# Gated cross-attention with a LoRA FFN on eight cores: key products placed ahead of the query transposes, filler matmuls in the early waits, and two weight loads issued from ScalarE

## The chip, the cores and the metric

The kernel runs on all 8 cores of one Trainium2 chip. Each core computes two of the sixteen batches, with its own copy of every weight, and no core talks to another. The metric is the device time in microseconds of the slowest core, from the start to the end of one execution; the median of several runs is quoted. TensorE has two clock levels here, 1.2 and 2.4 GHz, and the profile gives the granted clock as a share of the higher one.

## What is computed

Inputs are a token stream x (16 × 256 × 256), a context of the same shape, a key mask and two scalar gates. Cut to its core, the reference is:

```python
def xattn(x, context, mask):                  # 16 heads of 64
    q = x @ Wq; k, v = split(context @ Wkv)
    sim = clip(where(mask, (q @ k.T) * DH ** -0.5, -max), -5, 5)
    return (softmax(sim) @ v) @ Wo + bo

def ffn(x):                                   # top-1 of 8 experts
    top1 = argmax(softmax(x @ gate_W.T + gate_b))
    base = x @ wi_W.T + wi_b
    lora = (x @ lora_A[top1].T) @ lora_B[top1].T
    return relu(base + lora) @ wo_W.T + wo_b

x = x + tanh(g_xattn) * xattn(layernorm(x), ctx, mask)
x = x + tanh(g_ffn) * ffn(layernorm(x))
```

## The kernel before

Every engine runs a list of steps written out by hand, one table for each engine (TENSOR_ORDER, SCALAR_ORDER, VECTOR_ORDER, GPSIMD_ORDER and SYNC_ORDER). A step is a name, a batch (0 or 1) and a part: "k 0.1" is the second of four groups of keys of batch 0. An engine takes its steps strictly in the order of its table and waits on semaphores ahead of each; nothing overtakes.

Precision is kept by splitting each fp32 operand in two fp32r parts: ScalarE writes the rounded part (`w_hi`, lines 507 and 522), VectorE or GpSimd subtracts to get the rest (`w_lo`, lines 742 and 458), and TensorE multiplies hi·hi, lo·hi and hi·lo (`three`, lines 594 to 596). So a weight piece becomes usable in three steps on three engines: its DMA lands, "hi:wk 0.0" runs on ScalarE, "lo:wk 0.0" on VectorE or GpSimd. The same pair follows each product of TensorE: "k" on ScalarE copies the result out of PSUM as kT_hi, "k" on VectorE makes kT_lo, and that second step also frees the PSUM bank. The products q, k, v and the transposes xT take turns on two banks (g_ps), in the order of TENSOR_ORDER.

The stages of batch 0 are: x is normalised on VectorE (x_stats, with the power of -0.5 on GpSimd as x_rstd, then x_norm) and transposed on TensorE (xT, line 602); the context arrives transposed and is split (ctx); q and k are 12 matmuls of 128 × 256 for each group of four heads, v 6 matmuls of 128 × 512 for 128 keys and half the heads; scores takes q and k of a head pair into s_ps; clip on VectorE applies the mask bounds (line 852, bounds set once at line 843 from rows_in, the "smalls" load); probs makes exp on ScalarE in two forms (lines 522, 523) and the rest on GpSimd (line 483); apply multiplies with v (o_ps); den and norm divide; wo, x2 and the FFN steps follow. Batch 1 is interleaved.

SyncE issues every load. The weights of the first stages come in pieces of 256 KB (Wq, Wk, four each) and 512 KB (Wv, Wo, two each), issued without waits in the order of SYNC_ORDER, except that "x 1.0" waits for the transposes of batch 0 to have read x_in. Ahead of its table TensorE runs 11 matmuls of the identity with itself (line 610) that feed nothing:

```python
pe.wait_ge(ident_ready, 1)
for _ in range(WARM_UP):
    pe.matmul(g_ps[0][:, 0:128], ident[:, :], ident[:, :], start=True, stop=True)
for what, b, k in TENSOR:
    ps = bank(what, b, k) if (what, b, k) in bank_of else None
    if what != "apply":
        wait_bank(pe, what, b, k)
```

In the rows below, g_ps with wk is a key product, g_ps with wq a query product, g_ps with wv a value product, o_ps an apply.

Of the kernel before, what the change touches and what calls it, by code (L numbers as in the profile page):

```python
# [24 lines left out]

SCALAR_ORDER = (
# [46 lines left out]
def gated_cross_attention_and_lora_ffn(nc, x, ctxT, small, Wq, Wk, Wv, Wo, gateA, wiT, woT, lora_rows, out):  # L73
# [30 lines left out]
    with ExitStack() as ctx:  # L104
# [486 lines left out]
        def _(pe):  # L591
# [19 lines left out]
            for what, b, k in TENSOR:  # L611
                ps = bank(what, b, k) if (what, b, k) in bank_of else None
                if what != "apply":
                    wait_bank(pe, what, b, k)
# [373 lines left out]
```

## Time and profile before

| | us |
|---|---|
| median of 3 runs (139.86 to 140.71) | 139.94 |
| the profiled execution, whole time | 141.3 |
| the profiled execution, span of its slowest core (core 1) | 139.5 |
| spans of the eight cores | 136.5 to 139.5 |
| TensorE busy on core 1 | 124.8 |
| VectorE, ScalarE, GpSimd busy on core 1 | 100.7, 85.0, 76.2 |

The profile is of one execution. Its span runs from the first to the last instruction of a core; the whole time is 1.8 us longer. Times in the rows are microseconds from the start of the core's own span. Busy time of an engine can hold waits between matmuls that the records don't show, and durations of matmuls overlap: a row's start minus the next row's start is the pace.

### The profile page before, as it was taken

To read this page: it belongs to the slowest core of one execution; us is meant where nothing else is said; L and a number is where in the kernel's file an instruction comes from. 1 tells how busy PE (TensorE), PEld (TensorE's weight loads), DVE (VectorE), ACT (ScalarE), POOL (GpSimd) and SP (SyncE) were. 2 spreads that over 40 slices of the span, in tenths; PEclk is the share of its full clock that TensorE was granted. 3 is DMA by queue.
4 is the path that set the end of the run, shared out by engine and by line. 5 is a ranking of instruction groups with operands and counts; after the bars stand their busy time and mean duration, and the time that the engine had idled before them with its cause. 6 is when DMAs were issued, how large, how long until landed. Compare 5 with 4: busy or idle time off the path is not lost.

```text
span 139.5 us, 2637 instructions; the slowest of 8 cores (136.5 to 139.5 us)
## 1 busy us (share of the span) xinstructions
PE 124.8 (89%) x990; PEld 114.8 (82%) x990; DVE 100.7 (72%) x210; ACT 85.0 (61%) x135; POOL 76.2 (55%) x64
## 2 busy tenths in 40 slices
PE   5834998999999998999999999696959999989992
PEld 5834986798899997989999998495949998979991
DVE  0542499976899999898899998987798467341711
ACT  3137285949978999988966975769693510111600
POOL 3413455564399676899849885967982301300000
PEclk9995599999999999999999999999999999999999
DMA  4769992152900000000005200000000000110011
GB/s 136 177 202 359 337 278 108 33 193 19 362 2 0 2 0 5 0 0 0 5 9 219 75 5 0 0 0 5 2 0 0 0 5 0 38 38 0 5 38 38
DMA packets 4332, 9.39 MB, mean 67 GB/s; under 512 B 608, under 2 KB 1120, under 8 KB 4320
## 3 DMA queue, kind: packets, MB, share of 16 engines
q1 hardware_dynamic: 4320, 9.22, 20.6%
q8 instruction: 8, 0.13, 0.4%
q14 instruction: 4, 0.03, 0.1%
HBM read 8.70 MB, written 0.52 MB: 66 GB/s over the span
## 4 chain that ended last, share of the span: by engine, by line
PE 57%; POOL 12%; DVE 10%; DMA 7%; ACT 6%; issue 6%; SPq 1%; ACTq 0%; DVEq 0%; POOLq 0%
PE g_ps L594 10%; PE g_ps L596 9%; PE g_ps L595 9%; DMA w_buf<-in_Wq 7%; PE s_ps L625 6%; POOL probs_lo_part L483 5%; PE o_ps L594 5%; PE o_ps L595 4%; PE o_ps L596 4%; PE s_ps L594 3%; PE s_ps L596 3%; PE s_ps L595 3%; DVE exp_s L852 2%; POOL oT_lo L464 2%; POOL wi_lo L458 2%
## 5 line engine op out<-in xcount | busy, mean ns | idle before, releaser
L483 POOL TENSOR_TENSOR probs_lo_part<-exp_s,probs_hi_part 128x1024 fp32r<-128x1024 f32 (+1 forms) x16 | 37.7, 2361 | 14.0 <-ACT exp_s L523 14.0
L594 PE MATMUL o_ps<-probs_hi_part,v_hi 128*128 128x256 f32 x64 | 19.2, 300 | 3.2 <-POOL probs_lo_part L483 2.5
L852 DVE SCALAR_TENSOR_TENSOR exp_s<-s_ps,bound 128x1024 f32<-128x1024 f32 x16 | 19.5, 1221 | 3.1 <-PE s_ps L625 1.6
L522 ACT ACTIVATE probs_hi_part<-exp_s 128x1024 fp32r<-128x1024 f32 x16 | 16.9, 1056 | 2.6 <-DVE exp_s L852 2.5
L595 PE MATMUL o_ps<-probs_lo_part,v_hi 128*128 128x256 f32 x64 | 18.1, 282 | 0.0
L596 PE MATMUL o_ps<-probs_hi_part,v_lo 128*128 128x256 f32 x64 | 18.0, 282 | 0.0
L523 ACT ACTIVATE exp_s<-exp_s 128x1024 f32<-128x1024 f32 x16 | 16.7, 1046 | 0.0
L594 PEld LDWEIGHTS o_ps<-probs_hi_part,v_hi 128*128 128x128 f32 x64 | 12.1, 189 | 4.9 <-POOL probs_lo_part L483 3.1
L464 POOL TENSOR_TENSOR oT_lo<-o_raw,oT_hi 128x512 fp32r<-128x512 f32 x8 | 10.4, 1302 | 6.5 <-ACT oT_hi L507 6.5
L595 PEld LDWEIGHTS o_ps<-probs_lo_part,v_hi 128*128 128x128 f32 x64 | 12.2, 190 | 0.0
L596 PEld LDWEIGHTS o_ps<-probs_hi_part,v_lo 128*128 128x128 f32 x64 | 12.2, 190 | 0.0
L594 PE MATMUL g_ps<-xT_hi,wq_hi 128*128 128x256 f32 x32 | 9.9, 310 | 2.4 <-POOL wq_lo L458 1.8
L625 PE MATMUL s_ps<-qT_hi,kT_hi 64*128 64x256 f32 x64 | 10.7, 321 | 0.0
L594 PE MATMUL g_ps<-cT_hi,wk_hi 128*128 128x256 f32 x32 | 9.7, 303 | 1.2 <-DVE wk_lo L742 1.1
L594 PEld LDWEIGHTS g_ps<-xT_hi,wq_hi 128*128 128x128 f32 x32 | 6.5, 204 | 3.7 <-DVE xT_lo L742 2.1
L595 PE MATMUL g_ps<-xT_lo,wq_hi 128*128 128x256 f32 x32 | 9.5, 297 | 0.0
L596 PE MATMUL g_ps<-xT_hi,wq_lo 128*128 128x256 f32 x32 | 9.5, 296 | 0.0
L625 PE MATMUL s_ps<-qT_lo,kT_hi 64*128 64x256 f32 x64 | 9.4, 280 | 0.0
L596 PE MATMUL g_ps<-cT_hi,wk_lo 128*128 128x256 f32 x32 | 9.3, 292 | 0.0
L625 PE MATMUL s_ps<-qT_hi,kT_lo 64*128 64x256 f32 x64 | 9.3, 278 | 0.0
L594 PE MATMUL g_ps<-wf_hi,inter_hi 128*128 128x256 f32 x32 | 9.2, 289 | 0.0
L595 PE MATMUL g_ps<-cT_lo,wk_hi 128*128 128x256 f32 x32 | 9.3, 290 | 0.0
(174 smaller groups left out, 408.4 us busy)
## 6 DMA issues: line engine op xcount, KB each, us to landing
w_buf<-in_Wk SPq DMA_DIRECT2D x4, 256.0 KB, 9.0
w_buf<-in_Wv SPq DMA_DIRECT2D x2, 512.0 KB, 8.8
w_buf<-in_Wq SPq DMA_DIRECT2D x4, 256.0 KB, 9.2
w_buf<-in_Wo SPq DMA_DIRECT2D x2, 512.0 KB, 10.0
w_buf<-in_woT SPq DMA_DIRECT2D x2, 512.0 KB, 4.3
w_buf<-in_wiT SPq DMA_DIRECT2D x2, 512.0 KB, 3.9
x_in<-in_x SPq DMA_DIRECT2D x3, 256.0 KB, 2.9
c_in<-in_ctxT SPq DMA_DIRECT2D x2, 256.0 KB, 3.2
```

Of the source, the lines that this page charges most:

```text
L458: pool.tensor_tensor(w[1], buf, as_f32(w[0]), ALU.subtract).then_inc(split[name][k], 1)
L464: pool.tensor_tensor(oT[1][:, 2 * k:2 * k + 2, :], o_raw[:, s:s + 2, :], as_f32(oT[0][:, 2 * k:2 * k + 2, :]), ALU.subtract).then_inc(o_lo, 1)
L483: pool.tensor_tensor(lo, exp_s[:, k % 2, heads, :, :], as_f32(hi), ALU.subtract) \
L522: act.activation(probs[0][:, k % 2, :, :, :], c, ACT.Exp, scale=SCALE)
L523: act.activation(c, c, ACT.Exp, scale=SCALE).then_inc(exp_done, 1)
L594: pe.matmul(out_, cut_l(lhs[0]), cut_r(rhs[0]), start=start, stop=False)
L595: pe.matmul(out_, cut_l(lhs[0]), cut_r(rhs[1]), start=False, stop=False)
L596: return pe.matmul(out_, cut_l(lhs[1]), cut_r(rhs[0]), start=False, stop=stop)
L625: last = pe.matmul(s_ps[a][:, h, j, :], kT[kp][rows, slot, a, keys], qT[qp][rows, slot, a, :], start=j == 0 and n == 0, stop=j == JC - 1 a ...
L852: last = dve.scalar_tensor_tensor(exp_s[:, k % 2, :, :, :].rearrange("p h j t -> p (h j) t"), s_ps[k % 2][:, :, :, :].rearrange("p h j t - ...
```

## The change

The five tables are replaced. TensorE now takes the first key product ahead of the transposes, the second ahead of the first query product, and has seven "fill" steps of two identity matmuls each, six of them before the first query product. ScalarE issues two of the loads itself, ahead of everything else ("w:wk 0.0", "w:wq 0.0"); SyncE's table lacks them. The split of the context moves from GpSimd to VectorE, those of the first key piece and of query pieces 1 and 3 from VectorE to GpSimd, that of key piece 1 from GpSimd to VectorE. Half of "probs 0.5" moves to VectorE. From the first apply on, the tables differ in places by a step or two. The core of the diff, tables cut to their first lines:

```diff
 TENSOR_ORDER = (
-    "xT 0.0, k 0.0, q 0.0, v 0.0, k 0.1, scores 0.0, v 0.1, q 0.1, scores 0.1, v 0.2, q 0.2, k 0.2, apply 0.0, "
+    "fill 0.0, fill 0.1, fill 0.2, k 0.0, fill 0.3, fill 0.4, xT 0.0, fill 0.5, k 0.1, q 0.0, v 0.0, scores 0.0, "
+    "v 0.1, scores 0.1, q 0.1, v 0.2, q 0.2, k 0.2, apply 0.0, v 0.3, scores 0.2, scores 0.3, k 0.3, fill 0.6, "
...
 VECTOR_ORDER = (
-    "x_stats 0.0, x_stats 0.1, x_norm 0.0, lo:wk 0.0, xT 0.0, lo:wv 0.0, k 0.0, q 0.0, lo:wv 0.1, v 0.0, "
-    "lo:wq 0.1, bounds 0.0, k 0.1, clip 0.0, v 0.1, lo:wk 0.3, x_stats 1.0, q 0.1, clip 0.1, v 0.2, x_stats 1.1, "
+    "ctx 0.0, x_stats 0.0, x_stats 0.1, x_norm 0.0, lo:wk 0.1, k 0.0, xT 0.0, lo:wv 0.0, k 0.1, q 0.0, "
+    "bounds 0.0, lo:wv 0.1, clip 0.0, v 0.0, v 0.1, lo:gate 0.0, x_stats 1.0, q 0.1, v 0.2, clip 0.1, "
...
 SYNC_ORDER = (
-    "ctx 0.0, x 0.0, w:wk 0.0, w:wv 0.0, w:wq 0.0, w:wv 0.1, w:wk 0.1, w:wk 0.2, w:gate 0.0, w:wq 0.1, "
-    "x 1.0, smalls 0.0, w:wk 0.3, w:wq 0.2, w:wo 0.0, w:wq 0.3, w:wo 0.1, lora 0.0, w:wf 0.0, ctx 1.0, "
+    "ctx 0.0, x 0.0, w:wk 0.1, w:wv 0.0, w:wv 0.1, w:wk 0.2, smalls 0.0, w:wq 0.1, "
+    "w:gate 0.0, w:wq 0.2, x 1.0, w:wq 0.3, w:wo 0.0, ctx 1.0, w:wk 0.3, lora 0.0, w:wo 0.1, w:wf 0.0, w:wi 0.0, "
...
             for what, b, k in SCALAR:
                 src = bank(what, b, k) if what in FREES else None
-                if what.startswith("hi:"):
+                if what.startswith("w:"):
+                    src, buf, _, _ = PIECES[what[2:]][k]
+                    act.dma_start(buf, src).then_inc(loaded[what[2:]][k], 16)
+                elif what.startswith("hi:"):
...
             for what, b, k in TENSOR:
                 ps = bank(what, b, k) if (what, b, k) in bank_of else None
+                if what == "fill":
+                    for _ in range(2):
+                        pe.matmul(o_ps[1][:, 0, 0:128], ident[:, :], ident[:, :], start=True, stop=True)
+                    continue
```

TensorE, from the end of the 11 opening matmuls to the first matmul of the first query product. Before:

```order
L602 MATMUL g_ps<-ident,x_in 128x128 [waits x_normed]
L602 MATMUL g_ps<-ident,x_in 128x128 x3
L594 MATMUL g_ps<-cT_hi,wk_hi 128x256 [waits wk_split0,ctx_lo]
L595 MATMUL g_ps<-cT_lo,wk_hi 128x256
...
L594 MATMUL g_ps<-xT_hi,wq_hi 128x256 [waits wq_split0,xT_lo]
```

and now:

```order
L620 MATMUL o_ps<-ident 128x128 x6
L597 MATMUL g_ps<-cT_hi,wk_hi 128x256 [waits wk_split0,ctx_lo]
L598 MATMUL g_ps<-cT_lo,wk_hi 128x256
...
L620 MATMUL o_ps<-ident 128x128 x4
L605 MATMUL g_ps<-ident,x_in 128x128 [waits x_normed]
L605 MATMUL g_ps<-ident,x_in 128x128 x3
L620 MATMUL o_ps<-ident 128x128 x2
L597 MATMUL g_ps<-cT_hi,wk_hi 128x256 [waits wk_split1,ctx_lo,k_lo]
...
L597 MATMUL g_ps<-xT_hi,wq_hi 128x256 [waits wq_split0,xT_lo]
```

The transposes stand behind the first key product, the second key product ahead of the first query product, and twelve identity matmuls in between; each product's own waits are unchanged but for the bank that it takes.

ScalarE, from its start to the copy of the first query product out of PSUM (names ending in _loaded are landings, _mm ends of products). Before:

```order
L507 ACT_TABLE_LOAD
L507 ACTIVATE cT_hi<-c_in 128x512 [waits ctx_loaded]
L507 ACTIVATE wk_hi<-w_buf 128x2x256 [waits wk_loaded0]
L507 ACTIVATE wv_hi<-w_buf 128x2x512 [waits wv_loaded0]
L507 ACTIVATE wq_hi<-w_buf 128x2x256 [waits wq_loaded0]
L507 ACTIVATE xT_hi<-g_ps 128x512 [waits xT_mm]
L507 ACTIVATE kT_hi<-g_ps 128x512 [waits k_mm]
L507 ACTIVATE wk_hi<-w_buf 128x2x256 [waits wk_loaded1]
L507 ACTIVATE qT_hi<-g_ps 128x512 [waits q_mm]
```

and now:

```order
L513 DMA w_buf<-in_Wk 128x512
L513 DMA w_buf<-in_Wq 128x512
L506 ACT_TABLE_LOAD
L506 ACTIVATE cT_hi<-c_in 128x512 [waits ctx_loaded]
L506 ACTIVATE wk_hi<-w_buf 128x2x256 [waits wk_loaded0]
L506 ACTIVATE wk_hi<-w_buf 128x2x256 [waits wk_loaded1]
L506 ACTIVATE wq_hi<-w_buf 128x2x256 [waits wq_loaded0]
L506 ACTIVATE kT_hi<-g_ps 128x512 [waits k_mm]
L506 ACTIVATE xT_hi<-g_ps 128x512 [waits xT_mm]
L506 ACTIVATE wv_hi<-w_buf 128x2x512 [waits wv_loaded0]
L506 ACTIVATE kT_hi<-g_ps 128x512 [waits k_mm]
L506 ACTIVATE wv_hi<-w_buf 128x2x512 [waits wv_loaded1]
```

The two loads stand first, and the step that waits for key piece 1 stands ahead of the one for query piece 0; the first value piece stands behind both.

## Rows read from the trace of the kernel before

**Rows 1.** Spans and mean granted clock of three of the cores.

```profile
core 1: 139.5 us, clock 0.976
...
core 6: 138.5 us, clock 1.000
core 7: 136.5 us, clock 0.987
```

**Rows 2.** Busy time by stretch, core 1: stretch, its length, engines, PEclk, DMA share, GB/s.

```profile
7.00:10.50 3.50, 1.42 (x10) 1.22 (x11) 1.61 (x3) 1.23 (x2) 0.45 (x1) 0.98 0.62 203
...
14.00:17.00 3.00, 3.00 (x13) 2.96 (x14) 1.47 (x2) 0.35 (x2) 1.71 (x1) 0.50 1.05 343
...
25.00:30.00 5.00, 4.83 (x35) 3.87 (x32) 4.93 (x11) 3.77 (x6) 3.23 (x3) 1.00 0.44 157
...
40.00:60.00 20.00, 19.52 (x177) 18.13 (x177) 18.62 (x38) 18.41 (x30) 15.96 (x10) 1.00 0.01 2
```

**Rows 3.** First matmul of the first apply, cores 1, 6 and 7: start, duration.

```profile
30.39 0.28 PE L594 MATMUL o_ps<-probs_hi_part,v_hi 128*128 128x256 f32 x1
...
29.38 0.28 PE L594 MATMUL o_ps<-probs_hi_part,v_hi 128*128 128x256 f32 x1
...
27.38 0.28 PE L594 MATMUL o_ps<-probs_hi_part,v_hi 128*128 128x256 f32 x1
```

**Rows 4.** Chain that ended last, core 1, up to 30 us: start, time, what.

```profile
2.11 0.43 SPq L419
...
2.58 9.21 DMA w_buf<-in_Wq
...
12.52 1.27 POOL wq_lo L458
...
18.44 1.23 DVE wv_lo L742
19.67 0.60 DVE v_lo L742
...
21.30 1.48 DVE bound L843 x2
...
22.80 1.23 DVE exp_s L852
...
28.88 0.39 PE g_ps L594
```

**Rows 5.** TensorE, core 1: opening matmuls, transposes, one key matmul, start of query product.

```profile
1.53 5.06 PE L610 MATMUL g_ps<-ident 128*128 128x128 f32 x22 [1.53 <-POOL ident L432]
7.97 0.66 PE L602 MATMUL g_ps<-ident,x_in 128*128 128x128 f32 x4 [1.38 <-DVE x_in L760]
...
13.93 0.55 PE L594 MATMUL g_ps<-xT_hi,wq_hi 128*128 128x256 f32 x1 [1.82 <-POOL wq_lo L458]
...
16.63 0.63 PE L594 MATMUL g_ps<-wv_hi,cT_hi 128*128 128x512 f32 x1
```

**Rows 6.** Core 1: first steps on context, key piece 0, value piece 0, x; idle before, releaser.

```profile
3.46 0.63 ACT L507 ACTIVATE cT_hi<-c_in 128x512 fp32r<-128x512 f32 x1 [1.45 <-DMA c_in<-in_ctxT]
8.23 0.63 ACT L507 ACTIVATE wk_hi<-w_buf 128x512 fp32r<-128x512 f32 x1 [4.14 <-DMA w_buf<-in_Wk]
...
9.89 1.06 ACT L507 ACTIVATE wv_hi<-w_buf 128x1024 fp32r<-128x1024 f32 x1 [1.03 <-DMA w_buf<-in_Wv]
...
4.13 0.75 DVE L746 BATCH_NORM_STATS2 stats<-x_in 128x6 f32<-128x256 f32 x2 [4.13 <-DMA x_in<-in_x]
```

**Rows 7.** ScalarE's first step on value piece 0, cores 6 and 7.

```profile
10.30 1.06 ACT L507 ACTIVATE wv_hi<-w_buf 128x1024 fp32r<-128x1024 f32 x1 [2.47 <-DMA w_buf<-in_Wv]
...
9.07 1.06 ACT L507 ACTIVATE wv_hi<-w_buf 128x1024 fp32r<-128x1024 f32 x1 [1.44 <-DMA w_buf<-in_Wv]
```

**Rows 8.** ScalarE, core 1: two copies in a row.

```profile
12.35 0.58 ACT L507 ACTIVATE xT_hi<-g_ps 128x512 fp32r<-128x512 f32 x1
12.83 0.59 ACT L507 ACTIVATE kT_hi<-g_ps 128x512 fp32r<-128x512 f32 x1
```

More of the change, by code:

```diff
@@ L612, in _ @@
                 ps = bank(what, b, k) if (what, b, k) in bank_of else None
+                if what == "fill":
+                    assert TENSOR.index((what, b, k)) < TENSOR.index(("apply", 0, 1))
+                    for _ in range(2):
+                        pe.matmul(o_ps[1][:, 0, 0:128], ident[:, :], ident[:, :], start=True, stop=True)
+                    continue
                 if what != "apply":
```

62 rows, old and new, of tables (GPSIMD_ORDER, SCALAR_ORDER, SYNC_ORDER, TENSOR_ORDER) are left out of this document.

## The prediction, made before the changed kernel ran

> **What bounds the kernel now.** I read the spans of the cores first, then the first apply of each core, the busy time by stretch, the chain that ended last, and the first steps that wait for loads. The cores differ by 3 us [rows 1], and the clock doesn't sort them: core 6 has the full clock throughout and is slower than core 7. What sorts them is the start of the first apply [rows 3]. Core 1 starts it at 30.39 and has a span of 139.5, core 6 29.38 and 138.5, core 7 27.38 and 136.5: from the first apply to the end each takes 109.1 us, to a tenth. So the kernel is a start of 27 to 30 us and a body of constant length, in which TensorE is the bound (19.52 of 20 us busy, VectorE and ScalarE close behind at 18.6 and 18.4) [rows 2]. The products that TensorE does ahead of the first apply are the same twelve steps in both tables, in another order. The question is therefore when the first apply starts, and whether the body stays 109.1.
>
> The chain of core 1 tells what fills the start [rows 4]. The first query piece is issued at 2.58 and lands 9.21 later, at 11.8. Copy and split on ScalarE and GpSimd bring it to 13.8, and TensorE starts the query product at 13.93, after 1.82 idle [rows 5]. It then runs at a granted clock of 0.50, the 1.2 GHz level [rows 2]: its 12 matmuls, from 13.93 to 16.63, take 2.70 us. From 18.44 on the chain stands on VectorE, splits, bounds and clips one after the other, until the third key product can start at 28.88; VectorE is busy 4.93 of 5 us there [rows 2]. The first clip starts at 22.80, and the first apply 7.6 us later.
>
> **The unit prices.** A key product at full clock runs from 28.88 to the apply at 30.39, 1.5 us; a query product at the lower clock took 2.7. ScalarE's copies of 128x512 follow each other every 0.5 us (12.35, 12.83) [rows 8], one of a value piece takes 1.0 [rows 6]. VectorE's split of 128x512 is 0.60, of a value piece 1.23, a clip 1.23; GpSimd's split of 128x512 is 1.27 [rows 4].
>
> **The loads.** Four transfers come ahead of the first query piece: context, x, key piece 0 and value piece 0, 1.25 MB together. On core 1 they are used from 3.5, 4.1, 8.2 and 9.9 on, each time by an engine that had waited for them [rows 6]. With two queues the first four are context, x, key piece 0 and query piece 0, 1 MB, and behind them comes key piece 1. It ends at 1.25 MB in total, where value piece 0 ended before: 9.9 on core 1, 10.3 on core 6, 9.1 on core 7 [rows 6, 7]. I take these times for key piece 1. They decide, because ScalarE waits for key piece 1 ahead of query piece 0. ScalarE's own two issues, 0.47 each if they go at SyncE's pace (2.11 to 2.58) [rows 4], lie in the 1.45 us that it waited ahead of the context [rows 6] and cost nothing; with the context earlier than 3.0 they would cost what is then uncovered.
>
> The Trainium skill (DMA: Bandwidth & Descriptors, Issuing engines are not separate DMA queues) says that transfers from ScalarE and SyncE run on the same 16 DMA engines and interleave, so that a second issuing engine saves only issue time. By that rule what the second queue gains, context and x lose, which is the first rival below; if the share of 0.62 between 7 and 10.5 [rows 2] is room that one queue leaves, it is the fourth. No row shows two queues at once.
>
> **From key piece 1 to the first clip, on core 1.** Key piece 1 lands at 9.9. ScalarE copies it (to 10.4), query piece 0 (10.9) and the first keys (11.5); VectorE's split of those keys ends at 12.2 and frees the bank. Key product 1 runs from 12.3 to 13.8, query product 0 to 15.3, value product 0 to 16.8, scores, some 0.9, to 17.7. The other inputs are in time: GpSimd's split of query piece 0 at 12.2, VectorE's of xT at 12.8. ScalarE then copies key product 1 (14.3), value piece 1 (15.3) and query product 0 (15.8); VectorE splits that to 16.4, sets the bounds and splits value piece 1 (1.23) to 17.8. Scores and VectorE meet: the first clip starts at 17.8, key piece 1 plus 7.9, against 22.80 before.
>
> **From the first clip to the first apply.** The clip and one split take 1.8 us, and four products of 1.4 to 1.5 follow on TensorE (query 1, value 2, query 2, key 2), each bank being free by then: 7.6 us, as before. VectorE's split of key piece 3, its second clip and the first steps on batch 1's x move behind the split of value 2, and TensorE takes over as the bound. Sum: key piece 1 plus 15.5. For hand-offs between engines, and for GpSimd's filling of v, which now falls beside VectorE's first splits (the bounds step, two tiny instructions beside it, stretched to 1.48 [rows 4]), I add 0.4, from bounds of 0 and 1.5. First apply: 25.8 on core 1, 26.2 on core 6, 25.0 on core 7, against 30.39, 29.38 and 27.38.
>
> **The fill matmuls and the clock.** The 11 opening matmuls end at 6.6, 0.46 each [rows 5]. Six fills bring that to 9.4 at the latest, and key product 0 can't start earlier. It also needs its piece: landed by 8.2 if no later than before, plus 0.6 and 1.27 for copy and split, 10.1. So the first six fills are hidden behind that load, and if it is early they cost at most 2.8. Key product 0 ends at 11.6 at the latest, 0.7 after ScalarE could copy it. Six more fills and the transposes (0.66) lie between it and key product 1: 2.1 us at full pace, inside the wait for 12.3 if key product 0 has ended by 10.2, up to 1.4 late if not. What the fills buy is that TensorE is nowhere idle for long between 1.5 and 12, and I take it that the clock, which on core 1 fell once it had been idle on either side of the transposes, stays up: the query product at 1.5 in place of 2.7, and parts of its neighbours, 1.2 to 2.5 us. This is already in the sum, since every product stands at full clock. The seventh fill lies in the wait for the second probabilities; uncovered it costs 0.5, and I count 0.1.
>
> **The body.** After the first apply the steps left over on each engine are the same, so 109.1 should stand; single steps that move on full engines can cost or give up to 1 us, and I take 0.
>
> **Sum.** The last core is then core 6: 26.2 + 109.1 + 0.1 = 135.4, plus the 1.8 around the span (141.3 less 139.5): 137.2 for an execution like the profiled one, 4.1 less than its 141.3. That execution had a late core 1 and lay 1.4 above the median of 139.94. Cores 6 and 7 gain 3.2 and 2.4. For the median I take 3.6, between core 6 and the slowest, and get 136.3.
>
> **The rivals.**
> 1. *The second queue delays x.* If both queues share evenly, x lands between key piece 0's old time (8.2) and value piece 0's (9.9), and the reciprocal root now stands on GpSimd behind the split of key piece 0 (10.1). From x to the transposes it took 3.9 us (4.1 to 7.97) [rows 5, 6], so they come at 12.1 to 13.8, and key product 1, behind them in TensorE's order, at 13.2 to 14.9 in place of 12.3. That is 0.9 to 2.6 more; the middle gives 138.0. For it: one queue alone reaches a DMA share of 1.05 [rows 2]. Against: only 0.62 early. This is the skill's rule above, drawn to its end.
> 2. *The body gives it back.* ScalarE and VectorE are at 92% and 93% between 40 and 60 [rows 2]; a stall of one split and one copy at two places is 2.3 us: 138.6. Against: the moves there are of one or two steps.
> 3. *Slower.* ScalarE's order puts everything behind key piece 1. If the two queues share so badly that it lands 4.5 us later than I take, at 14.4, TensorE idles behind its fills, the clock falls as it did, and two products cost 1.2 more each: 14.4 + 15.9 + 2.4 = 32.7, 2.3 above 30.39: 142.2. It decides from a landing of 12.1, with the low clock. Against: no more bytes stand ahead of it than ahead of value piece 0 before.
> 4. *The second queue brings more than order.* The pieces land 2 us earlier, as the early share has room: 134.3.
>
> That the fills don't hold the clock up is inside the range: 1.2 to 2.5 less gain, 137.5 to 138.8.
>
> **How the numbers follow.** Forecast 0.60, rival 1 0.17, rival 2 0.13, rival 3 0.06, rival 4 0.04. A difference of 1% is about what a measurement of this kernel can tell from none: the bounds are 138.5 and 141.3. The forecast, rival 4, 0.12 of rival 1 and 0.05 of rival 2 lie below: 0.81 faster, 0.13 within, 0.06 slower. The range reaches from rival 4's time to a little over rival 2's, 134.3 to 138.9.
>
> **What would show it.** Right: the first query product starts near 13.8 on the late cores, with 1.5 us for its 12 matmuls; granted clock 1.00 from 7 to 20; first clip at 17 to 18, first apply at 25 to 26.5, and 109.1 from there. Wrong: key piece 1 landing after 11; TensorE idle over 2 us ahead of the query product; a body over 110; a first apply later than 27.

## The result, and the profile after

The changed kernel takes 147.41 us (median of 4 runs, 146.75 to 147.8) against 140.32 in the runs of the kernel before taken with it: ratio 1.049, 95% interval 1.042 to 1.056, so 5% slower where 136.3 us was forecast. The profiled execution took 147.05. Now and then an execution is slower at a lower granted clock on some cores (151.11 us in d1 below), and the ratios leave such executions out, so they can differ in the last digit from the quotient of the medians. Spans and clocks first, against [rows 1]:

```profile
core 0: 144.7 us, clock 0.976
core 1: 137.5 us, clock 1.000
...
core 6: 145.2 us, clock 0.976
core 7: 142.4 us, clock 0.988
```

The spread is now 8 us, and the clock sorts the cores. The first apply of cores 0, 1, 6 and 7, against [rows 3]:

```profile
32.48 0.28 PE L597 MATMUL o_ps<-probs_hi_part,v_hi 128*128 128x256 f32 x1
...
25.19 0.28 PE L597 MATMUL o_ps<-probs_hi_part,v_hi 128*128 128x256 f32 x1
...
29.89 0.28 PE L597 MATMUL o_ps<-probs_hi_part,v_hi 128*128 128x256 f32 x1
...
28.88 0.28 PE L597 MATMUL o_ps<-probs_hi_part,v_hi 128*128 128x256 f32 x1
```

Core 1 starts it 5.2 us earlier than before and yet gains only 2.0 in span. So there are two losses. On cores 1 and 4 the start went as forecast; on the other six it came at 28.9 to 32.5. And the body, 109.1 on every core before, is span less first apply: 112.3 on core 1, 113.5 on core 7, 115.3 on core 6.

**The start.** The chain of core 0, to set beside [rows 4]:

```profile
1.17 7.72 DMA x_in<-in_x
8.92 0.77 DVE stats L755 x2
...
10.30 0.71 POOL rstd L450
11.03 3.57 DVE x_in L769 x2
14.64 1.12 PE g_ps L605 x4
```

Before, the first query piece headed the chain. Now it is x, used from 8.92 (4.91 on this core before, 4.13 on core 1 [rows 6]), and behind it the normalising of x takes 3.57 us, five times its own time. What GpSimd did meanwhile on core 0:

```profile
10.96 1.26 POOL L457 TENSOR_TENSOR wq_lo<-w_buf,wq_hi 128x512 fp32r<-128x512 f32 x1
...
12.28 0.96 POOL L475 MEMSET v_hi<- 128x1024 f32 x1
13.17 0.96 POOL L476 MEMSET v_lo<- 128x1024 f32 x1
```

The root ends, GpSimd goes straight on to its split of query piece 0 and the filling of v, and VectorE's x_norm ends 0.5 after the last of them. On core 1 the same step is free, as x came early and query piece 0 had not been copied yet:

```profile
8.12 0.73 DVE L769 TENSOR_SCALAR x_in<-x_in,moments,rstd 128x256 f32<-128x256 f32 x2 [0.81 <-POOL rstd L450]
...
9.31 1.27 POOL L457 TENSOR_TENSOR wq_lo<-w_buf,wq_hi 128x512 fp32r<-128x512 f32 x1 [1.23 <-ACT wq_hi L506]
```

In the kernel before, the step took 1.66 us on all eight cores, already more than twice its own time, beside GpSimd's split of the context (6.18 to 7.45 on core 1):

```profile
6.26 1.66 DVE L760 TENSOR_SCALAR x_in<-x_in,moments,rstd 128x256 f32<-128x256 f32 x2 [0.82 <-POOL rstd L451]
```

So against the kernel before, the step lost 1.9 us. TensorE on core 0 shows what the wait costs (compare [rows 5]), and the windows of core 0 what the clock did:

```profile
14.64 1.12 PE L605 MATMUL g_ps<-ident,x_in 128*128 128x128 f32 x4 [3.99 <-DVE x_in L769]
```

```profile
14.00:18.00 4.00, 3.36 (x16) 3.36 (x17) 3.11 (x6) 1.54 (x2) 0.13 (x1) 0.50 0.33 90
18.00:22.00 4.00, 4.00 (x24) 3.73 (x23) 1.67 (x3) 2.55 (x4) 0.00 (x0) 0.77 0.96 368
```

After 3.99 us without work the granted clock is 0.50, the 1.2 GHz level, and the second key product, the first thing of weight behind it, runs at that pace. All but the last fill step had run by 10.65.

The key pieces were not late. ScalarE's first step on key piece 1, cores 1, 6 and 7, against the 9.9, 10.3 and 9.1 that were forecast:

```profile
8.08 0.63 ACT L506 ACTIVATE wk_hi<-w_buf 128x512 fp32r<-128x512 f32 x1 [2.77 <-DMA w_buf<-in_Wk]
...
7.86 0.63 ACT L506 ACTIVATE wk_hi<-w_buf 128x512 fp32r<-128x512 f32 x1 [2.42 <-DMA w_buf<-in_Wk]
...
9.23 0.63 ACT L506 ACTIVATE wk_hi<-w_buf 128x512 fp32r<-128x512 f32 x1 [1.95 <-DMA w_buf<-in_Wk]
```

**The body.** Busy time by stretch on core 1, against [rows 2]:

```profile
7.00:10.50 3.50, 3.50 (x34) 3.50 (x32) 2.30 (x7) 1.84 (x4) 1.89 (x2) 1.00 0.84 286
...
40.00:60.00 20.00, 17.66 (x150) 16.10 (x151) 19.04 (x34) 16.49 (x26) 12.61 (x8) 1.00 0.00 1
```

Early, TensorE is now full and the DMA share up from 0.62 to 0.84. But between 40 and 60 TensorE has lost 1.9 us of busy time (19.52 before), while VectorE's went up. GpSimd and VectorE on core 1 at that place, and the TensorE row behind them:

```profile
47.30 1.29 POOL L482 TENSOR_TENSOR probs_lo_part<-exp_s,probs_hi_part 128x512 fp32r<-128x512 f32 x1 [0.43 <-ACT exp_s L526]
...
48.55 2.37 POOL L457 TENSOR_TENSOR wi_lo<-w_buf,wi_hi 128x1024 fp32r<-128x1024 f32 x1
...
48.71 2.76 DVE L751 TENSOR_TENSOR probs_lo_part<-exp_s,probs_hi_part 128x512 fp32r<-128x512 f32 x1
...
51.49 0.69 DVE L751 TENSOR_TENSOR v_lo<-g_ps,v_hi 128x512 fp32r<-128x512 f32 x1
```

```profile
51.52 0.39 PE L597 MATMUL o_ps<-probs_hi_part,v_hi 128*128 128x256 f32 x1 [2.17 <-DVE probs_lo_part L751]
```

VectorE's new half of probs 0.5 started 0.16 after GpSimd's split of wi and ended 0.55 after it: 2.76 us for a step that takes 0.69 elsewhere. TensorE waits for it.

### The profile page after: what moved, and what is told of

The parts are those of the page before. It is cut to its first block, busy times and chain, and to the rows that moved or that the text cites. A ratio compares the mean times of both kernels' runs of the same rounds, so it can differ in the third digit from the quotient of the medians.

```text
span 145.2 us, 2695 instructions; the slowest of 8 cores (137.3 to 145.2 us)
## 1 busy us (share of the span) xinstructions
PE 128.2 (88%) x1018; PEld 118.7 (82%) x1018; DVE 105.5 (73%) x210; ACT 85.4 (59%) x135; POOL 76.8 (53%) x65
## 4 chain that ended last, share of the span: by engine, by line
PE 44%; DVE 25%; POOL 12%; issue 7%; DMA 7%; ACT 2%; SPq 0%; DVEq 0%; POOLq 0%
PE g_ps L597 9%; PE g_ps L598 7%; PE g_ps L599 7%; POOL probs_lo_part L482 6%; DVE exp_s L861 4%; DMA x_in<-in_x 4%; PE o_ps L597 3%; DMA x<-in_x 3%; PE s_ps L597 3%; PE s_ps L598 3%; PE s_ps L599 3%; PE s_ps L634 3%; PE o_ps L599 3%; PE o_ps L598 3%; DVE x_in L769 2%
## 5 line engine op out<-in xcount | busy, mean ns | idle before, releaser
L482 POOL TENSOR_TENSOR probs_lo_part<-exp_s,probs_hi_part 128x1024 fp32r<-128x1024 f32 (+1 forms) x16 | 36.5, 2287 | 15.4 <-ACT exp_s L526 15.4
L597 PEld LDWEIGHTS o_ps<-probs_hi_part,v_hi 128*128 128x128 f32 x64 | 12.6, 197 | 9.0 <-POOL probs_lo_part L482 5.4
L598 PE MATMUL o_ps<-probs_lo_part,v_hi 128*128 128x256 f32 x64 | 18.6, 290 | 0.0
L599 PE MATMUL o_ps<-probs_hi_part,v_lo 128*128 128x256 f32 x64 | 18.6, 290 | 0.0
L463 POOL TENSOR_TENSOR oT_lo<-o_raw,oT_hi 128x512 fp32r<-128x512 f32 x8 | 10.8, 1361 | 5.6 <-ACT oT_hi L506 5.6
L598 PEld LDWEIGHTS o_ps<-probs_lo_part,v_hi 128*128 128x128 f32 x64 | 12.7, 199 | 0.0
L599 PEld LDWEIGHTS o_ps<-probs_hi_part,v_lo 128*128 128x128 f32 x64 | 12.7, 199 | 0.0
L532 ACT ACTIVATE o_raw<-o_ps 64x256 f32<-64x256 f32 x16 | 6.1, 381 | 10.2 <-PE o_ps L599 8.5
L457 POOL TENSOR_TENSOR wq_lo<-w_buf,wq_hi 128x512 fp32r<-128x512 f32 x4 | 5.2, 1306 | 7.9 <-ACT wq_hi L506 7.9
```

What stands on the lines that cost most here:

```text
L457: pool.tensor_tensor(w[1], buf, as_f32(w[0]), ALU.subtract).then_inc(split[name][k], 1)
L463: pool.tensor_tensor(oT[1][:, 2 * k:2 * k + 2, :], o_raw[:, s:s + 2, :], as_f32(oT[0][:, 2 * k:2 * k + 2, :]), ALU.subtract).then_inc(o_lo, 1)
L482: pool.tensor_tensor(lo, exp_s[:, k % 2, heads, :, :], as_f32(hi), ALU.subtract) \
L532: act.activation(o_raw[0:64, slot, :], o_ps[k % 2][64:128, 0, :], ACT.Copy)
L597: pe.matmul(out_, cut_l(lhs[0]), cut_r(rhs[0]), start=start, stop=False)
L598: pe.matmul(out_, cut_l(lhs[0]), cut_r(rhs[1]), start=False, stop=False)
```

## The experiments

Times are medians; the ratio is to the kernel before in the same comparison, whose median lay between 139.69 and 140.34. "First apply" and "body" are read on each core as above.

**a1: GpSimd does the whole of probs 0.5.**

```diff
-    "xT 1.0, norm 0.1, q 0.3, clip 0.4, biases 0.0, k 1.0, q 1.0, clip 0.5, norm 0.2, norm 0.3, probs 0.5, "
+    "xT 1.0, norm 0.1, q 0.3, clip 0.4, biases 0.0, k 1.0, q 1.0, clip 0.5, norm 0.2, norm 0.3, "
```

> The changed kernel with one edit: 'probs 0.5' is taken out of VectorE's table, so GpSimd does both halves, as before the change. Theory A (a VectorE operation with both ends in SBUF stands still while GpSimd works on SBUF): the half took 2.76 us there in place of 0.69, beside GpSimd's lo:wi 0.0, and held up all behind it; without it the body (first apply to end of span) falls from 112.2 to about 110.4 on core 1, and the time from 147.1 to about 145.2. Theory B (the body's 3 us come from the many moved steps, or from the late residual load, and this half is cover): the body stays within 0.5 us of 112.2 and the time at 146.5 to 147.5. The start is untouched in both.

143.28 us, ratio 1.023 (1.015 to 1.030). The body is 110.2 to 110.3 on all eight cores; the start spreads as before the edit (first apply 25.6 to 30.9). Theory A. The time falls by more than 2 us: the levels of 113.5 and 115.3 are gone too, and the latest first apply is 30.9 in place of 32.5.

**b1: the same half, alone, added to the kernel before.**

```diff
-    "xT 1.0, q 0.3, norm 0.1, clip 0.4, biases 0.0, k 1.0, q 1.0, clip 0.5, norm 0.2, norm 0.3, v 1.0, clip 0.6, "
+    "xT 1.0, q 0.3, norm 0.1, clip 0.4, biases 0.0, k 1.0, q 1.0, clip 0.5, norm 0.2, norm 0.3, probs 0.5, v 1.0, clip 0.6, "
```

> The kernel before with one part of the change: 'probs 0.5' added to VectorE's table behind norm 0.3, so that the two engines do a half each. Theory A (VectorE waits out GpSimd's running operation): the half is stretched from 0.69 to 1.3 to 2.8 us, depending on what GpSimd does at that moment, and the body grows from 109.1 by 0.6 to 2; time 0.6 to 2 us above before, start unchanged. Theory B (the loss in the changed kernel belongs to its other moves): body 109.1 to 109.5, time as before.

139.92 us, ratio 0.999 (0.995 to 1.003), body 109.1 to 109.2 everywhere. Theory B's numbers, but not its reading: the half takes 0.69 us on all eight cores, because nothing of GpSimd's runs when it starts. Core 1:

```profile
50.80 1.29 POOL L483 TENSOR_TENSOR probs_lo_part<-exp_s,probs_hi_part 128x512 fp32r<-128x512 f32 x1 [0.42 <-ACT exp_s L523]
52.13 0.69 DVE L742 TENSOR_TENSOR probs_lo_part<-exp_s,probs_hi_part 128x512 fp32r<-128x512 f32 x1
```

**c4: the half stays on VectorE, the split of wi moves on GpSimd.**

```diff
-    "x_rstd 1.0, probs 0.1, probs 0.2, ctx 1.0, lo:wo 0.1, probs 0.3, o 0.0, probs 0.4, probs 0.5, lo:wi 0.0, "
-    "probs 0.6, o 0.1, probs 0.7, lo:wf 0.0, probs 1.0, probs 1.1, o 0.2, o 0.3, residual 0.0, probs 1.2, "
+    "x_rstd 1.0, probs 0.1, probs 0.2, ctx 1.0, lo:wo 0.1, probs 0.3, o 0.0, probs 0.4, probs 0.5, "
+    "probs 0.6, o 0.1, lo:wi 0.0, probs 0.7, lo:wf 0.0, probs 1.0, probs 1.1, o 0.2, o 0.3, residual 0.0, probs 1.2, "
```

> The changed kernel with GpSimd's lo:wi 0.0 moved from behind 'probs 0.5' to behind 'o 0.1'; VectorE keeps its half of probs 0.5. In the run of the kernel before with this half on VectorE the half took 0.69 us and the body stayed 109.1, so theory A now says: it is not the half but what GpSimd starts ahead of it. The half takes 0.7 here, and the body falls from 112.2 to 113.5 to about 110.2, as where GpSimd did both halves (start as in the changed kernel), time about 143.3. Rival: the split of wi only blocks another VectorE step at its new place, body above 111.5.

143.94 us, ratio 1.025 (1.019 to 1.031), body 111.0 to 111.2 on all cores. Core 2 is at the very times of core 1 above:

```profile
47.30 1.29 POOL L482 TENSOR_TENSOR probs_lo_part<-exp_s,probs_hi_part 128x512 fp32r<-128x512 f32 x1 [0.43 <-ACT exp_s L526]
...
48.71 0.69 DVE L751 TENSOR_TENSOR probs_lo_part<-exp_s,probs_hi_part 128x512 fp32r<-128x512 f32 x1
49.43 0.69 DVE L751 TENSOR_TENSOR v_lo<-g_ps,v_hi 128x512 fp32r<-128x512 f32 x1
...
56.99 2.41 POOL L457 TENSOR_TENSOR wi_lo<-w_buf,wi_hi 128x1024 fp32r<-128x1024 f32 x1
...
57.66 0.69 DVE L751 TENSOR_TENSOR v_lo<-g_ps,v_hi 128x512 fp32r<-128x512 f32 x1
```

```profile
61.77 0.39 PE L597 MATMUL o_ps<-probs_hi_part,v_hi 128*128 128x256 f32 x1 [1.56 <-POOL probs_lo_part L482]
```

That settles the half: started at the same 48.71, it takes 0.69 without the split beside it and 2.76 with it, and apply 0.5 now starts 24.2 after the first apply, 0.3 ahead of a1. My 110.2 was still wrong, since the split of 2.4 us now stands ahead of probs 0.7 and apply 0.7 waits 1.56: one wait traded for another. The last row of VectorE, which has one operand in PSUM, lies in the middle of that split and takes 0.69.

**a4: the start of the changed kernel, the body of the one before.** Each engine's new table up to about the second apply, then the old one's remaining steps. TensorE's, from the seam:

```diff
-    "apply 0.1, xT 1.0, q 0.3, scores 0.4, scores 0.5, apply 0.2, k 1.0, q 1.0, apply 0.3, v 1.0, q 1.1, "
+    "apply 0.1, scores 0.4, q 0.3, xT 1.0, scores 0.5, apply 0.2, k 1.0, q 1.0, apply 0.3, v 1.0, q 1.1, "
...
```

> The changed kernel's tables up to the second apply (on the other engines up to the step beside it), and from there on the rest in the order of the kernel before; probs 0.5 whole on GpSimd. Theory A and C (the body's loss is in the later tables): body back to 109.1 to 109.5 on every core, start as in the changed kernel, so time 147.1 less 3.1 to 6, 143 to 144. Theory D (the body is longer because of how it is entered: loads that land later, steps left undone at the first apply): body stays above 111 with the old tables too, time 145.5 or more.

141.97 us, ratio 1.018 (1.010 to 1.026). The body is 109.1 to 109.2 on all cores, with first applies from 26.0 to 32.0. So all of the body's loss is in the later tables, none in how the body is entered. That it came out 1 us under what was expected may lie in the start, whose spread differs from run to run (slowest first apply 31.99 here, 32.48 in the changed kernel).

**c3: all of the changed kernel, three edits.**

```diff
-    "apply 1.2, scores 1.4, scores 1.5, apply 1.3, x2T 0.0, v 1.3, scores 1.6, gateT 0.0, scores 1.7, gate 0.0, "
+    "apply 1.2, scores 1.4, scores 1.5, apply 1.3, x2T 0.0, v 1.3, gateT 0.0, scores 1.6, gate 0.0, scores 1.7, "
```

besides the edit of a1 and that of a3 below.

> The changed kernel with three edits: GpSimd's split of query piece 0 waits for x_norm; probs 0.5 whole on GpSimd; on TensorE 'gateT 0.0, scores 1.6, gate 0.0, scores 1.7' as before in place of 'scores 1.6, gateT 0.0, scores 1.7, gate 0.0'. The first two together should give first apply 25.9 to 26.8 and body 110.2; if the last 1.1 us of the body is the gate products standing behind scores 1.7 (VectorE's choice then ends after apply 1.4, and TensorE waits for down_s), the body is 109.2 to 109.4 and the time 137.8 to 138.1. Rival: the 1.1 us is of other moves, body stays at 110.0 or more, time 138.8.

139.04 us, ratio 0.993 (0.991 to 0.996), body 110.2 to 110.4. The rival: the place of the gate products isn't the cause of the last 1.1 us.

**d3: new tables up to apply 0.7, old ones behind.** The other tables are cut at the step beside it; the seam of TensorE's:

```diff
-    "v 1.2, apply 0.7, k 1.2, scores 1.2, scores 1.3, k 1.3, apply 1.0, q 1.3, apply 1.1, wo 0.0, wo 0.1, "
+    "v 1.2, apply 0.7, k 1.2, scores 1.2, scores 1.3, k 1.3, q 1.3, apply 1.0, apply 1.1, wo 0.0, wo 0.1, "
...
```

> The changed kernel with the mended start, probs 0.5 whole on GpSimd and no seventh fill, in its own order up to apply 0.7 and in the order of the kernel before from there on. Without the seventh fill the body of before is 108.8; c3, with it, has 110.3. If the 1.1 us arises in the tail (query product 1.3 behind apply 1.0, x2, gate, downT): body 108.9 to 109.2. If it arises in the middle (xT 1.0 ahead of q 0.3, scores 0.5 ahead of k 1.0, the split of wi): body 109.6 or more.

138.85 us, ratio 0.989 (0.983 to 0.995), body 109.4 to 109.6. The expectation says "no seventh fill", but the kernel that ran still has it ("fill 0.6" is in its table, and runs at 31.21 on core 0). So it is to be set beside bodies that have it too: 109.15 in b2 below, all in the old order, and 110.25 in c3. Of the 1.1 us, 0.35 arises ahead of apply 0.7 and 0.75 behind. It is a sum of small moves on full engines; which ones stays open.

**a2 and a3: two ways to free x_norm.** a2 moves the filling of v behind "lo:wq 0.2"; a3 makes GpSimd wait:

```diff
-    "lo:wk 0.0, x_rstd 0.0, lo:wq 0.0, ones 0.0, lo:wq 0.1, lo:wk 0.2, lo:wq 0.2, probs 0.0, lo:wq 0.3, "
+    "lo:wk 0.0, x_rstd 0.0, lo:wq 0.0, lo:wq 0.1, lo:wk 0.2, lo:wq 0.2, ones 0.0, probs 0.0, lo:wq 0.3, "
```

```diff
                     pool.wait_ge(rounded[name][k], 1)
+                    if what == "lo:wq" and k == 0:
+                        wait(pool, x_normed, 0)
```

> The changed kernel with one edit: GpSimd's filling of v ('ones 0.0') moved behind lo:wq 0.2, out of the stretch in which VectorE normalises x. Theory A: x_norm, 3.56 us on six cores, loses the part beside the fills and takes 1.7 at most; transposes and first apply come 1.8 earlier on those cores (first apply 27 to 30.7), cores 1 and 4 are unchanged, time 145.3. Theory B (x and the keys come too late from two queues, x_norm is in no chain): first apply unchanged to 0.5 us, time 147. The fills could block another VectorE step where they now stand, which would give up to 1 us back.

> The changed kernel with one added wait: GpSimd's split of query piece 0 waits for x_norm. Theory A: x_norm takes 0.7 to 0.8 on all cores, transposes come 2.8 earlier on the six late cores; the split of query piece 0 comes 0.8 later than now, beside the transposes, and isn't late. First apply 26.5 to 30, granted clock near 1.00 through the start, time 144.3 to 144.8. Theory B (late transfers alone): first apply moves by under 1 us, time 146.5 to 147.5.

a2: 144.08 us, ratio 1.030 (1.022 to 1.037); x_norm takes 1.66 to 1.74 where it still meets the split, 0.74 on two cores; first apply 26.5 to 28.5. a3: 142.83, ratio 1.020 (1.014 to 1.025); x_norm 0.73 everywhere, first apply 25.7 to 26.7 on all eight cores. Core 0:

```profile
9.13 0.73 DVE L771 TENSOR_SCALAR x_in<-x_in,moments,rstd 128x256 f32<-128x256 f32 x2 [0.82 <-POOL rstd L450]
```

Theory A, and by more than I expected: though x is still used only from 6.4 to 8.0, TensorE waits at most 0.32 us for the transposes, and the clock stays at 1.00 from 7 to 20 us on all eight cores. The start is then 0.5 to 0.7 us behind the one forecast (25.0 to 26.2). a3 also shows what lies between two levels of the body. Cores 1 and 2 wait the same 2.17 us for apply 0.5, at the same time (53.03 and 53.02). Their windows behind it:

```profile
50.00:60.00 10.00, 7.83 (x59) 7.23 (x58) 9.65 (x14) 6.18 (x11) 5.00 (x4) 0.83 0.00 0
```

```profile
50.00:60.00 10.00, 7.83 (x68) 6.81 (x67) 9.72 (x15) 7.00 (x12) 5.48 (x4) 1.00 0.00 0
```

Core 1 (first row) fell to a mean of 0.83, core 2 did not; the bodies are 113.6 and 112.3. Step by step the two are level up to apply 0.5, and core 1 is 1.5 behind at the scores after it and 1.3 at the end. The third level, near 115, was seen on single cores of the changed kernel, a2 and a3. These three cores, and no other of the three runs, have a second TensorE wait of 1.6 to 1.9 us, for GpSimd's rest of the probabilities (1.90 at 85.45 on core 6 of the changed kernel, whose chain also has a residual load of 4.62 us). It had no experiment of its own, so what causes it stays open.

**b2: mended start and old body together** (the edits of a3 and a4).

> The changed kernel's start with GpSimd's split of query piece 0 waiting for x_norm, and the rest in the order of the kernel before. If the two losses are separate and add up: first apply 25.7 to 26.7 as with the wait alone, body 109.1, spans up to 136.0, time 137.5 to 137.9, about 1.4% under before. If the body still depends on the start (theory D): body above 110, time 139 or more.

137.82 us (137.81 to 137.86), ratio 0.980 (0.975 to 0.985). The losses are separate and add up: taken from 147.41, the start mended (a3) gives 4.6 us, the body mended (a4) 5.4, and both 9.6.

```profile
core 1: 135.1 us, clock 1.000
core 2: 135.1 us, clock 1.000
core 3: 136.0 us, clock 0.998
```

First apply 25.9 to 26.8, body 109.1 to 109.2. This version beats both kernels.

**b3: one queue.** From b2, ScalarE's two loads go back to SyncE.

```diff
-    "w:wk 0.0, w:wq 0.0, ctx 0.0, hi:wk 0.0, hi:wk 0.1, hi:wq 0.0, k 0.0, xT 0.0, hi:wv 0.0, k 0.1, hi:wv 0.1, "
+    "ctx 0.0, hi:wk 0.0, hi:wk 0.1, hi:wq 0.0, k 0.0, xT 0.0, hi:wv 0.0, k 0.1, hi:wv 0.1, q 0.0, hi:wq 0.1, "
...
-    "ctx 0.0, x 0.0, w:wk 0.1, w:wv 0.0, w:wv 0.1, w:wk 0.2, smalls 0.0, w:wq 0.1, w:gate 0.0, w:wq 0.2, x 1.0, "
+    "ctx 0.0, x 0.0, w:wk 0.0, w:wq 0.0, w:wk 0.1, w:wv 0.0, w:wv 0.1, w:wk 0.2, smalls 0.0, w:wq 0.1, "
```

> As b2, but key piece 0 and query piece 0 issued by SyncE, behind x and ahead of key piece 1, so there is one queue. Theory Q (the second queue delays x): x is used from 4.1 to 4.9 as before the change (with two queues 6.4 to 8.0), and the transposes stop being late; key piece 1 lands at 9.9 to 10.5, later than the 7.9 to 9.7 with two queues, so the first clip comes at 17.8 to 18.5 and the first apply at 25.8 to 26.5: time within 0.5 us of b2. Rival (the second queue is a plain gain): first apply 1 to 2 us later than b2, time 138.8 to 139.8. Rival (it is a plain loss): first apply 24.5 to 25.5, time 136.5.

138.76 us, ratio 0.986 (0.979 to 0.992), between theory Q and its first rival. x is used from 4.7 to 5.7, but x_norm starts only at 8.4 to 10.5: the root waits on GpSimd behind the split of key piece 0, and TensorE's key product 0 stands ahead of the transposes. First apply 25.7 to 27.7. ScalarE's first step on key piece 0 starts at 5.8 to 7.8 and on key piece 1 at 8.4 to 9.8; in b2, on two queues, at 4.7 to 6.1 and 7.7 to 9.2, with x used from 6.7 to 8.1. So the second queue brings the keys 0.6 to 1.7 earlier and x 2 later. The intervals overlap: that it gains the 0.9 us between the medians is likely, not shown.

**d2: the second queue alone, added to the kernel before.**

```diff
+    "w:wk 0.0, w:wq 0.0, ctx 0.0, hi:wk 0.0, hi:wv 0.0, hi:wq 0.0, xT 0.0, k 0.0, hi:wk 0.1, q 0.0, "
...
-    "ctx 0.0, x 0.0, w:wk 0.0, w:wv 0.0, w:wq 0.0, w:wv 0.1, w:wk 0.1, w:wk 0.2, w:gate 0.0, w:wq 0.1, "
+    "ctx 0.0, x 0.0, w:wv 0.0, w:wv 0.1, w:wk 0.1, w:wk 0.2, w:gate 0.0, w:wq 0.1, "
```

> The kernel before with one part of the change: key piece 0 and query piece 0 issued by ScalarE. Theory Q (two queues share, so x comes 2 to 3 us later and query piece 0 some 3 us earlier): x is used from 6 to 8 (4.1 to 4.9 before), the transposes start at 10 to 12 (8 before), the query product, which waited until 13.9 for its piece, starts at 13 to 15 and the first apply lies within 1 us of 27.4 to 30.4: time 139 to 141, no difference that can be told. Rival (second queue a plain gain): first apply 26 to 28.5, time 138 or less. Rival (plain loss): first apply 29.5 to 32, time 142.

143.43 us, ratio 1.022 (1.018 to 1.026): the rival "plain loss". x is used from 6.3 to 8.4, and TensorE, whose order begins with the transposes, stands idle until 10.1 to 12.2. On core 3:

```profile
12.22 1.12 PE L605 MATMUL g_ps<-ident,x_in 128*128 128x128 f32 x4 [5.63 <-DVE x_in L763]
```

From 9 to 15 us:

```profile
9.00:12.00 3.00, 0.00 (x0) 0.00 (x0) 2.11 (x7) 0.28 (x1) 1.93 (x2) 0.70 0.98 339
12.00:15.00 3.00, 2.78 (x13) 2.78 (x14) 1.76 (x4) 1.89 (x3) 1.28 (x1) 0.50 0.38 100
```

The clock falls in the wait. Earlier, from 3 to 8 us, core 4 in this run and in the kernel before:

```profile
3.00:8.00 5.00, 3.31 (x17) 3.12 (x16) 1.23 (x6) 1.15 (x2) 0.06 (x1) 1.00 0.90 254
```

```profile
3.00:8.00 5.00, 3.59 (x18) 3.30 (x17) 2.89 (x8) 0.74 (x2) 1.93 (x2) 1.00 0.88 223
```

Over the eight cores the means are a share of 0.90 and 260 GB/s against 0.85 and 229; from 1 to 8 us they are 215 and 203 GB/s. So two queues move some 6% more in all by 8 us, far less than the two pieces that now go beside context and x: key piece 0, used from 4.4 to 6.8 in place of 6.2 to 8.2, comes earlier and x later. First apply 29.2 to 31.8. In b2, where the key product stands ahead of the transposes, the same two loads do no such harm.

**c2 and d1: other orders on two queues.** Both from c1 below. c2 gives ScalarE x and query piece 0, with key piece 0 behind the context on SyncE's queue; d1 puts x ahead of the context.

```diff
-    "w:wk 0.0, w:wq 0.0, ctx 0.0, hi:wk 0.0, hi:wk 0.1, hi:wq 0.0, k 0.0, xT 0.0, hi:wv 0.0, k 0.1, hi:wv 0.1, "
+    "w:x 0.0, w:wq 0.0, ctx 0.0, hi:wk 0.0, hi:wk 0.1, hi:wq 0.0, k 0.0, xT 0.0, hi:wv 0.0, k 0.1, hi:wv 0.1, "
...
-    "lo:wk 0.0, x_rstd 0.0, lo:wq 0.0, ones 0.0, lo:wq 0.1, lo:wk 0.2, lo:wq 0.2, probs 0.0, lo:wq 0.3, "
+    "x_rstd 0.0, lo:wk 0.0, lo:wq 0.0, ones 0.0, lo:wq 0.1, lo:wk 0.2, lo:wq 0.2, probs 0.0, lo:wq 0.3, "
```

```diff
-    "ctx 0.0, x 0.0, w:wk 0.1, w:wv 0.0, w:wv 0.1, w:wk 0.2, smalls 0.0, w:wq 0.1, w:gate 0.0, w:wq 0.2, x 1.0, "
+    "x 0.0, ctx 0.0, w:wk 0.1, w:wv 0.0, w:wv 0.1, w:wk 0.2, smalls 0.0, w:wq 0.1, w:gate 0.0, w:wq 0.2, x 1.0, "
```

> As c1, but ScalarE's queue carries x and query piece 0, SyncE's context, key piece 0, key piece 1, and x's reciprocal root stands ahead of the split of key piece 0 on GpSimd. If x is late only because it stands behind the context on a queue that shares with another one: x is used from 4 to 5.5 (6.7 to 8.1 in b2), the transposes wait for nothing, the first clip comes 7.9 after key piece 1, first apply 25.2 to 26.2, time 136.8 to 137.2. Rival: the bytes are the same and the key pieces come later in return (key piece 0 used after 9), first apply as in c1 or up to 1 us later, time 137.5 to 138.4.

> As c1 (mended start, body of before, no seventh fill), with x issued ahead of the context on SyncE's queue and x's statistics ahead of the context's split on VectorE. Theory X (x is what still holds up the start): x is used from 4.5 to 6.5 in place of 5.9 to 8.3, the transposes wait for nothing but key product 0, first clip 7.7 after key product 0 has ended, first apply 24.6 to 26.3 on all cores, body 108.8, time 136.0 to 136.9. Rival (the four first transfers share the engines, so that all end near 7 whatever the order): x is used from 6 or later, first apply as in c1, 24.6 to 27.1, time 137.5 to 138.

Both missed. c2: 141.11 us, ratio 1.008 (1.005 to 1.011), x used from 5.2 to 7.3, first apply 26.5 to 30.0. d1: 140.85, ratio 1.005 (1.003 to 1.007), x from 3.8 to 6.4, first apply 26.7 to 30.1. In each, what was put second comes late in return; in d1 on core 1 it is the context, and with it key product 0:

```profile
8.10 0.63 ACT L509 ACTIVATE cT_hi<-c_in 128x512 fp32r<-128x512 f32 x1 [5.16 <-DMA c_in<-in_ctxT]
```

Theory X falls: x is the last link in b2, but moving it up costs more elsewhere. Key product 0, which stands ahead of the transposes, starts at 8.7 to 10.8 in these two and at 6.8 to 8.9 in c1. That the first four transfers share the same engines is the likely reason.

**b4 and c1: the fills.** From b2, b4 drops all seven fill steps, c1 only "fill 0.6".

```diff
-    "v 0.1, scores 0.1, q 0.1, v 0.2, q 0.2, k 0.2, apply 0.0, v 0.3, scores 0.2, scores 0.3, k 0.3, fill 0.6, "
+    "v 0.1, scores 0.1, q 0.1, v 0.2, q 0.2, k 0.2, apply 0.0, v 0.3, scores 0.2, scores 0.3, k 0.3, "
```

> As b2, without the fill matmuls of TensorE. Theory F (the fills hold the clock): the granted clock falls to 0.50 somewhere between 8 and 18 on most cores, the first products take 2.7 in place of 1.5, first apply 1.2 to 2.5 later than in b2, time 138.8 to 140.2. Rival (with the keys first TensorE is busy enough): clock stays 1.00, first apply as in b2 or 0.5 earlier, time 137.2 to 137.9.

> As b2 (mended start, body of before), without 'fill 0.6' alone. Without all fills the body was 108.8 in place of 109.15 on every core, so I expect 108.8 here too, first apply 25.9 to 26.8 as in b2, time 137.4 to 137.6. Rival: the 0.35 us came from elsewhere, or without this fill the clock falls after the first apply: body 109.1 or more.

b4: 140.65 us, ratio 0.998 (0.993 to 1.004), first apply 24.6 to 29.6. Core 7, without and with the fills (b4, then b2):

```profile
11.00:14.00 3.00, 2.71 (x11) 2.31 (x12) 2.20 (x4) 2.13 (x3) 2.95 (x5) 0.50 1.04 304
```

```profile
11.00:14.00 3.00, 3.00 (x24) 2.85 (x24) 1.56 (x2) 2.04 (x4) 2.38 (x5) 1.00 0.94 297
```

Theory F: 11 matmuls in 3 us at the low clock against 24 at the full one. Without the fills four cores (2, 3, 4 and 7) run one to three of their first products at the slow pace, and the time is 2.8 us over b2's. The other four start the first apply at 24.6 to 27.1, just as the eight cores of c1 do: no cost of the six early fills shows.

One pair of cores looks as if it showed one. Core 0 of b4 has its first clip at 16.32, core 0 of c1 at 17.35. But query product 0, behind all six fills, starts at 12.05 and 12.09 on them. The difference is the bounds step, b4 first, then c1:

```profile
14.92 0.23 DVE L855 TENSOR_SCALAR bound<-rows_in 128x4 f32<-128x4 uint8 x2
...
15.50 1.94 POOL L460 TENSOR_TENSOR wq_lo<-w_buf,wq_hi 128x512 fp32r<-128x512 f32 x1 [2.59 <-ACT wq_hi L509]
```

```profile
14.91 1.29 POOL L460 TENSOR_TENSOR wq_lo<-w_buf,wq_hi 128x512 fp32r<-128x512 f32 x1 [1.94 <-ACT wq_hi L509]
14.96 1.34 DVE L855 TENSOR_SCALAR bound<-rows_in 128x4 f32<-128x4 uint8 x2
```

This is a third meeting of the same kind: with GpSimd's split of query piece 1 begun 0.05 ahead of it, the step takes 1.34 us in place of 0.23. It is stretched on seven cores of the changed kernel and on six of b2. By the first apply up to 0.4 us of it is left: in c1 that comes 12.7 behind the start of query product 0 on core 2, where the step is free, and 13.1 behind it on the other seven.

c1: 137.86 us, ratio 0.987 (0.982 to 0.991), body 108.8 to 108.9. The seventh fill costs 0.3 of body; in the time this can't be told from b2.

## Why the prediction was wrong, step by step

1. *Loads.* Key piece 1 on core 1 at 9.9: measured 8.08, and 7.86 on core 6, earlier than taken; on core 7 9.23 against 9.1. Some room was there, as rival 4 has it (share 0.84 against 0.62 at the opening), and even on one queue (b3) it comes at 8.4 to 9.8.
2. *x.* Rival 1 came true as well: x used from 6.0 to 8.9 in place of 4.1 to 4.9, and d2 shows that the second queue alone does it. I had priced it at 0.9 to 2.6 of start. In b2 key product 1 starts 2.9 to 3.6 behind the first use of its piece in place of the forecast 2.4, so x costs 1.2 there at most; in the changed kernel more went because of the next step. The rule of the Trainium skill that I had cited (DMA: Bandwidth & Descriptors, Issuing engines are not separate DMA queues) says that transfers of two issuers interleave on the same engines. d2 agrees in the main: 215 GB/s with the second queue and 203 without from 1 to 8 us, so it adds little speed, and x pays for what comes earlier.
3. *"GpSimd's filling of v, which now falls beside VectorE's first splits ... I add 0.4, from bounds of 0 and 1.5."* This is the failed step of the start. The filling and the split of query piece 0 fell beside x_norm, not the later splits, and cost 2.8 us there (0.73 became 3.56), outside my bounds. The trace before had two hints: the 1.48 of the bounds step [rows 4], which I cited, and the 1.66 of x_norm itself, which lay unnamed in the 3.9 us from x to the transposes of rival 1. The further loss followed from the clock, which I had taken to be safe: the fills stood ahead of the wait, not in it. The bounds step, which I did name, was stretched again, by 1.1 us of which at most 0.4 reached the first apply. With the wait for x_norm mended (a3) the first apply is 25.7 to 26.7, against a forecast of 25.0 to 26.2.
4. *Key piece 1 plus 15.5 and 0.4.* On core 1 query product 0 takes 1.5 us, as forecast, with first clip at 16.90 and first apply at 25.19 (forecast 17.8 and 25.8). But the piece was 1.8 early, so the way from it took 17.1 in place of 15.9: two misses that nearly cancel. From clip to apply it was 8.3, and 7.9 on most other cores, in place of 7.6.
5. *"The body ... single steps that move on full engines can cost or give up to 1 us, and I take 0."* This is the larger failure. It costs 3.1 us on the best cores: 2.0 by the half of probs 0.5 started behind GpSimd's split of wi, 1.1 by small moves; and 1.3 more where the clock fell behind the wait, 3 where a second wait came too. I had named the half's move in the description of the change and priced it nowhere. Rival 2 came nearest, with a stall of one split and one copy at 2.3 us, but for engines that are full, and not for a step that has to wait for another engine's.
6. *The fills.* I had them at 1.2 to 2.5 us of gain; b4, without them, is 2.8 us slower than b2 (140.65 against 137.82). They could not help where the wait came behind them. The seventh cost 0.3, against my 0.1.
7. *"... the clock doesn't sort them: core 6 has the full clock throughout ..."* The clock column says so, the matmuls don't. Core 6 before, from 13 to 17 us, against 13 matmuls in 3 us at 0.50 on core 1 [rows 2]:

```profile
13.00:17.00 4.00, 3.63 (x15) 3.47 (x16) 1.97 (x4) 1.20 (x3) 2.09 (x2) 1.00 1.00 307
```

The 12 matmuls of its first query product start within 2.5 us, as on cores 1, 2 and 4, while on cores 0, 3, 5 and 7 they start within 1.4. Cores 1, 2, 4 and 6 start the first apply at 28.6 to 30.4, the others at 27.4 to 28.4. So TensorE's pace in that product did sort the cores, though the column didn't. The sum rested on the starts, not on this reading.

The sum was wrong by two losses, each of which alone turns the gain into a loss: 1.020 with the body's alone (a3), 1.018 with the start's alone (a4). b2, which lacks both, lies at 0.980 of before, and the forecast of 136.3 at 0.974. Of the 1.5 us between them, 0.6 is the latest first apply (26.8 against 26.2), and 0.9 is what I had taken off for the median.

The Trainium skill (SBUF — State Buffer, Who interferes with whom) says that VectorE and GpSimd share one pair of ports, which the operation that starts first holds to its end. The Trainium skill also says there that a VectorE step with two SBUF inputs competes with a GpSimd step that reads SBUF, and that tensor_scalar can compete with any. The trace agrees: the half of probs (two SBUF inputs) waits for the split of wi, x_norm (a tensor_scalar) even for memsets, and v_lo, with one operand in PSUM, takes its 0.69 beside that split (57.66 in c4). Had I taken this rule to every VectorE step of the two tables, both places would have stood out as risks. The order alone would not have given the price: x_norm is free on cores 1 and 4, and the half in b1.

## What to carry to other kernels

When a step moves between VectorE and GpSimd, or an unguarded GpSimd step comes to stand behind the one that VectorE waits for, look up what the other engine starts just ahead of it: a step that is cheap alone can cost the other's time as well once they meet, and here a single added wait on GpSimd took the ratio from 1.049 to 1.020. A step that the trace before shows longer than its own time elsewhere is the place to look first. Fillers ahead of a wait did not hold the clock through it (3.99 us on core 0). The second DMA queue mostly reordered the landings (d2: 6% more bytes by 8 us, x 2.2 to 3.6 us later), so it pays only if the first thing computed isn't what it delays.

## What the runs showed of the hardware that I had not expected

- Who starts first decides the price: x_norm behind GpSimd's split took 3.56 in place of 0.73, while in a3 on core 0 GpSimd's split of query piece 0, begun at 10.01 beside VectorE's split of key piece 1 (9.78 to 10.46), took 1.59 in place of 1.27.
- The same wait of 2.17 us lowers the clock on some cores and not on others (a3: 0.83 and 1.00), which puts identical programs 1.3 us apart.
- The clock column can read 1.00 while matmuls of 128x256 start 0.21 us apart (core 6 of the kernel before; core 4 of b4 has 25 matmuls from 13 to 18 us): the pace of the matmuls has to be read beside it.
